# Wide small products, another load order and a later low-weight split ahead of the first step of a gated residual kernel

## What was changed

The products of v, count, a and the sum of a get 128 moving columns: their 8 columns are repeated 16 times by a broadcast access pattern (`wide`), and the results are read from the first 8. Their order becomes v, count, a, bias row, sum of a, then x of batch 0 turned. Wo is loaded second instead of third, and wg2 ahead of x of batch 1. The low part of the weights is made in step 0 on VectorE, after the second pair of gains, instead of before step 0; ScalarE no longer waits for the second half of the turned x before it makes the high part.

```diff
--- before.py
+++ after.py
@@ -248,13 +248,13 @@
         def _(sp):
 
             sp.dma_start(wv_sb[:].rearrange("p k e -> p (k e)"), wv).then_inc(s_wv, 16)
+            sp.dma_start(wo_sb[:].rearrange("p k e -> p (k e)"), wo).then_inc(s_wo, 16)
             sp.dma_start(consts_sb[:], consts).then_inc(s_consts, 16)
-            sp.dma_start(wo_sb[:].rearrange("p k e -> p (k e)"), wo).then_inc(s_wo, 16)
             sp.dma_start(x_sb[:, 0], x_v[0]).then_inc(x_loaded[0], 16)
             sp.dma_start(wg_a[:].rearrange("p k e -> p (k e)"), wga).then_inc(s_wga, 16)
             sp.dma_start(wg_x[:, :, 0:D], wgx.rearrange("p (k e) -> p k e", k=KB)).then_inc(s_wgx, 16)
+            sp.dma_start(wg2_sb[:], wg2.to_broadcast([P, D])).then_inc(s_wg2, 16)
             sp.dma_start(x_sb[:, 1], x_v[1]).then_inc(x_loaded[1], 16)
-            sp.dma_start(wg2_sb[:], wg2.to_broadcast([P, D])).then_inc(s_wg2, 16)
 
 
             sp.wait_ge(x_loaded[0], 16)
@@ -382,7 +382,6 @@
             act.wait_ge(gain_ready, 1)
             evacuate(0, 0, xT[:, 0, 0])
             act.wait_ge(half_ready, 1)
-            act.wait_ge(first_k1_ready, 1)
             act.wait_ge(s_wgx, 16)
             act.wait_ge(cov_ready, 1)
             nc.scalar.activation(wg_hi[:], wg_x[:, 0], ACT.Copy).then_inc(wg_hi_ready, 1)
@@ -500,7 +499,7 @@
             def per_partition(c):
                 return cols_sb[:, c:c + KB].unsqueeze(2).unsqueeze(3).to_broadcast([P, KB, P // LO, BATCH])
 
-            v_psum = e_bank[1][:, 0:KB * BATCH].rearrange("p (k n) -> p k n", k=KB)
+            v_psum = e_bank[1][:, 0:KB * P].rearrange("p (k n) -> p k n", k=KB)[:, :, 0:BATCH]
             nc.vector.tensor_tensor(lanes(v_lanes), both(v_psum), per_partition(C_BV), ALU.add).then_inc(v_lanes_ready, 1)
 
             dve.wait_ge(count_ready, 1)
@@ -515,7 +514,7 @@
                 lanes(row_lanes, GAMMA_ROW, 2),
                 cols_sb[:, C_GAMMA:C_GAMMA + 2 * KB].rearrange("p (c k) -> p k c", c=2).unsqueeze(2).to_broadcast([P, KB, P // LO, 2])).then_inc(row_lanes_ready, 1)
 
-            a_psum = e_bank[2][:, 0:KB * BATCH].rearrange("p (k n) -> p k n", k=KB)
+            a_psum = e_bank[2][:, 0:KB * P].rearrange("p (k n) -> p k n", k=KB)[:, :, 0:BATCH]
             aT = a_lanes[:, :, 0:BATCH]
             dve.wait_ge(aT_ready, 1)
             nc.vector.tensor_tensor(lanes(a_lanes), both(a_psum), per_partition(C_BO), ALU.add).then_inc(a_lanes_ready, 1)
@@ -539,9 +538,6 @@
             dve.wait_ge(bias_psum, 1)
             split(bias_parts, h_bank[1][:, 0:D]).then_inc(bias_parts_ready, 1)
 
-            dve.wait_ge(wg_hi_ready, 1)
-            nc.vector.tensor_tensor(wg_lo[:], wg_x[:, 0], wg_hi[:].bitcast(f32), ALU.subtract).then_inc(wg_lo_ready, 1)
-
             dve.wait_ge(rows_psum, 1)
             split(row_parts, e_bank[3][:, 0:D]).then_inc(row_parts_ready, 1)
             dve.wait_ge(ss_a_psum, 1)
@@ -566,6 +562,11 @@
 
                     dve.wait_ge(xg_psum, n + 1)
                     nc.vector.tensor_copy(xg_gain[:, 2 * n:2 * n + 2].rearrange("p b d -> p (b d)"), gain_bank[n][:]).then_inc(xg_gain_ready, 1)
+
+                def low_weights():
+
+                    dve.wait_ge(wg_hi_ready, 1)
+                    nc.vector.tensor_tensor(wg_lo[:], wg_x[:, 0], wg_hi[:].bitcast(f32), ALU.subtract).then_inc(wg_lo_ready, 1)
 
                 def bracket_rows(i):
 
@@ -660,6 +661,7 @@
                         low_part()
                     if first:
                         x_gains(1)
+                        low_weights()
                     logit(2)
                     if s == LAST:
                         rows_split(s - 1)
@@ -689,28 +691,38 @@
 
             warm_up(WARM_UP)
 
-            pe.wait_ge(keep_ready, 1)
-            for k in range(KB):
-                last = mm(e_bank[0][:, 0:P], ones_b[:], keep_b[:, k].unsqueeze(1).to_broadcast([P, P // BATCH, BATCH]), start=(k == 0), stop=(k == KB - 1))
-            last.then_inc(count_ready, 1)
+            def wide(ap):
+                return ap.unsqueeze(1).to_broadcast([P, P // BATCH, BATCH])
 
             pe.wait_ge(s_wv, 16)
             pe.wait_ge(s_cols, 16)
             for e in range(KB):
                 for k in range(KB):
-                    last = mm(e_bank[1][:, e * BATCH:(e + 1) * BATCH], wv_sb[:, k, e * P:(e + 1) * P], cond[:, k],
+                    last = mm(e_bank[1][:, e * P:(e + 1) * P], wv_sb[:, k, e * P:(e + 1) * P], wide(cond[:, k]),
                               start=(k == 0), stop=(k == KB - 1))
             last.then_inc(v_ready, 1)
-            pe.wait_ge(s_row, 16)
-            mm(h_bank[1][:, 0:D], lane_ones, bg1_row, start=True, stop=False)
+
+            pe.wait_ge(keep_ready, 1)
+            for k in range(KB):
+                last = mm(e_bank[0][:, 0:P], ones_b[:], wide(keep_b[:, k]), start=(k == 0), stop=(k == KB - 1))
+            last.then_inc(count_ready, 1)
 
             pe.wait_ge(s_wo, 16)
             pe.wait_ge(v_lanes_ready, 1)
             for e in range(KB):
                 for k in range(KB):
-                    last = mm(e_bank[2][:, e * BATCH:(e + 1) * BATCH], wo_sb[:, k, e * P:(e + 1) * P], v_lanes[:, k, 0:BATCH],
+                    last = mm(e_bank[2][:, e * P:(e + 1) * P], wo_sb[:, k, e * P:(e + 1) * P], wide(v_lanes[:, k, 0:BATCH]),
                               start=(k == 0), stop=(k == KB - 1))
             last.then_inc(aT_ready, 1)
+
+            pe.wait_ge(s_row, 16)
+            mm(h_bank[1][:, 0:D], lane_ones, bg1_row, start=True, stop=False)
+
+            pe.wait_ge(a_lanes_ready, 1)
+            pe.wait_ge(cleared, 2)
+            for k in range(KB):
+                last = mm(e_bank[1][:, 0:P], ones[:], wide(a_lanes[:, k, 0:BATCH]), start=(k == 0), stop=(k == KB - 1))
+            last.then_inc(a_sum_ready, 1)
 
             def turn_block(slot, k):
 
@@ -723,13 +735,6 @@
             pe.wait_ge(x_loaded[0], 16)
             for k in range(KB):
                 turn_block(0, k)
-
-            pe.wait_ge(a_lanes_ready, 1)
-            pe.wait_ge(cleared, 2)
-            for k in range(KB):
-                last = mm(e_bank[1][:, 0:BATCH], ones[:], a_lanes[:, k, 0:BATCH], start=(k == 0), stop=(k == KB - 1))
-            last.then_inc(a_sum_ready, 1)
-
 
             pe.wait_ge(s_wga, 16)
             for k in range(KB):
```

## The computation

```python
mask = (cond < 0.8)                        # per batch and dimension; one index forced on if a row is all zero
x = x + mask[:, None, :] * x
v = cond @ Wv.T + bv
attn = v @ Wo.T + bo                       # (8, 256), the same for all tokens of a batch
gate_in = concatenate([x, broadcast(attn)], axis=-1)
h1 = gelu(gate_in @ Wg1.T + bg1)
g = sigmoid(h1 @ Wg2.T + bg2)
fused = g * attn + (1 - g) * x
out = x + layernorm(fused) * gamma + beta
```

## The kernel as it stood

| what | value |
|---|---|
| time, median of 2 runs | 75.82 us (75.66 to 75.98) |
| profiled execution: its time / its span | 74.95 us / 73.2 us |
| mean granted TensorE clock | 0.945 |
| busy: TensorE / VectorE / ScalarE / GpSimd | 90% / 67% / 69% / 52% |
| chain that ended last, share of TensorE | 72% |
| share of DMA in that chain (the load of Wo) | 7% |

### Profiler output for the unedited kernel

One profiled execution on the slowest core, in us unless ns is written; L12 is line 12 of the kernel. 1 busy time (PEld: TensorE's weight loads), 2 busy tenths in 40 slices (PEclk: granted clock), 3 DMA queues, 4 the chain that ended last, 5 costly groups with the idle time before them and its releaser, 6 DMA issues.

```text
span 73.2 us, 1544 instructions
## 1 busy us (share of the span) xinstructions
PE 65.7 (90%) x459; PEld 59.4 (81%) x459; DVE 48.9 (67%) x206; ACT 50.5 (69%) x175; POOL 38.4 (52%) x78
## 2 busy tenths in 40 slices
PE   4995999999997999999999999999999999957910
PEld 4973996899996799999999999999999988846600
DVE  0073117678678938987896997898789699593320
ACT  0760032078899599989989989998998955932430
POOL 7300000003996993995696599299569656028000
PEclk9999555699999999999999999999999999999996
DMA  0979981000002932527607715542400700613225
GB/s 9 293 215 365 406 252 69 0 0 2 9 0 40 383 155 65 226 99 224 258 2 287 219 67 235 150 193 101 195 0 0 287 4 4 280 64 141 88 85 202
DMA packets 3890, 10.38 MB, mean 142 GB/s; under 512 B 549, under 2 KB 1066, under 8 KB 3882
## 3 DMA queue, kind: packets, MB, share of 16 engines
q1 hardware_dynamic: 3592, 10.01, 38.5%
q10 hardware_dynamic: 290, 0.28, 1.1%
HBM read 6.09 MB, written 4.20 MB: 141 GB/s over the span
## 4 chain that ended last, share of the span: by engine, by line
PE 72%; ACT 8%; DMA 7%; issue 3%; POOL 2%; DVE 2%; SPq 1%; POOLq 0%
PE bank L795 33%; PE bank L718 10%; PE bank L818 9%; DMA wo_sb<-in_wo 7%; PE bank L845 5%; PE bank L802 5%; ACT junk_a L402 3%; PE bank L736 3%; PE bank L711 2%; PE bank L837 2%; ACT bank L396 2%; PE bank L852 2%; POOL rs L319 1%; DVE ln_rhs L573 1%; PE bank L730 1%
## 5 line engine op out<-in xcount | busy, mean ns | idle before, releaser
L306 POOL TENSOR_TENSOR xg<-x_sb,xg_gain 128x1024 f32<-128x1024 f32 x8 | 18.9, 2371 | 15.1 <-DVE xg_gain L568 15.1
L795 PE MATMUL bank<-wg_x,xT 128*128 128x266 f32 x72 | 22.5, 405 | 0.5 <-DVE z L555 0.5
L555 DVE CUSTOM_DVE_ANT_0 junk_v<-bank,wg_sb 128x256 f32<-128x256 f32 x32 | 13.4, 419 | 6.1 <-ACT bank L396 5.9
L402 ACT ACTIVATE junk_a<-bank,stat 128x256 f32<-128x256 f32 x32 | 14.9, 468 | 0.7 <-PE bank L818 0.7
L795 PE MATMUL bank<-wg_hi,xT_hi 128*128 128x266 f32 x28 | 13.5, 482 | 0.0
L583 DVE SCALAR_TENSOR_TENSOR xg<-xg,pt,bank 128x256 f32<-128x256 f32 x30 | 13.0, 475 | 0.6 <-PE bank L845 0.6
L795 PEld LDWEIGHTS bank<-wg_x,xT 128*128 128x128 f32 x72 | 11.8, 199 | 1.8 <-DVE z L555 0.9
L376 ACT ACTIVATE xT<-bank,gain 128x512 f32<-128x512 f32 x15 | 10.3, 684 | 3.8 <-PE bank L718 3.8
L396 ACT ACTIVATE bank<-bank 128x256 f32<-128x256 f32 x32 | 12.2, 382 | 0.0
L319 POOL TENSOR_TENSOR rs<-ve,minus_half 128x4 f32<-128x4 f32 x8 | 8.3, 1037 | 6.3 <-DVE ve L621 6.3
L718 PE MATMUL bank<-consts_sb,x_sb 128*128 128x128 f32 x64 | 10.3, 291 | 0.0
(11 more groups left out here) (101 smaller groups left out, 105.5 us busy)
## 6 DMA issues: line engine op xcount, KB each, us to landing
x_sb<-in_x SPq DMA_DIRECT2D x8, 512.0 KB, 3.8
out<-xg SPq DMA_DIRECT2D x6, 512.0 KB, 2.6
out<-xg SPq DMA_DIRECT2D x3, 256.0 KB, 2.0
xg_gain<-late_gain_rows SPq DMA_DIRECT2D x1, 512.0 KB, 4.4
wv_sb<-in_wv SPq DMA_DIRECT2D x1, 256.0 KB, 2.9
wo_sb<-in_wo SPq DMA_DIRECT2D x1, 256.0 KB, 5.0
wg_a<-in_wga SPq DMA_DIRECT2D x1, 256.0 KB, 5.9
wg_x<-in_wgx SPq DMA_DIRECT2D x1, 256.0 KB, 6.2
```

The lines of the kernel that those rows point to most:

```text
L306: pool.tensor_tensor(xg[:, b], x_sb[:, x_slot(b, u)], xg_gain[:, b:b + 1].to_broadcast([P, TILES, D]), ALU.mult).then_inc(xg_ready, 1)
L402: nc.scalar.activation(junk_a[:, u, i], e_pair(b, u, i // 2)[:, (i % 2) * D:(i % 2 + 1) * D], ACT.Square, bias=stat[:, u, i, BATCH:BATCH + ...
L555: nc.vector.tensor_tensor_reduce(junk_v[:, i], h_bank[i % 2][:, 0:D], wg2_sb[:], 1.0, 0.0, ALU.mult, ALU.add, accum_out=z[:, u, i:i + 1]). ...
L795: mm(h_bank[i % 2][:, 0:GATE_COLS], x1, w, start=(n == 0), stop=False)
```

## Measured

New time over old: 0.963, so faster.

| | before | changed |
|---|---|---|
| time, median | 75.44 us (75.01 to 76.89, 10 executions) | 72.89 us (72.02 to 77.03, 11 executions) |
| ratio | | 0.963, 95% interval 0.958 to 0.968 |
| profiled execution: its time / its span | 74.95 / 73.2 us | 73.65 / 71.9 us |
| mean granted TensorE clock | 0.945 | 0.979 |
| busy: TensorE / VectorE / ScalarE / GpSimd | 90% / 67% / 69% / 52% | 88% / 69% / 70% / 54% |

The change is 2.5 us faster. The ratio leaves disturbed executions out; each kernel here also has executions whose time is some microseconds off, and the experiments show what TensorE's clock has to do with it.

The account below looks back on a forecast made before the run. Before step 0 the kernel was taken as bound by TensorE, mostly at its lower clock. Shorter products (3.0 us) and Wo's earlier landing (0.2 us) gave about 3.1 us: 72.7 us, range 71.6 to 75.0.

Parts of the forecast that it names:

- a gain of 3.1 us ahead of step 0: Before step 0: products at full clock and Wo's earlier landing save about 3.1 us, which should reach the end.
- the bias product: Before step 0: at full clock it goes from 1.91 to about 0.87 us, estimated from a full-clock gate.
- Widening is nearly free at full clock: Small products before step 0: 128 columns cost no more than 8, which are held by weight loads; 0.11 us per turn.
- The terms of the sum: Before step 0, if the clock stays full: four shorter pieces of TensorE work save 3.0 us together.
- The turn: Turn of x0 before step 0: at full clock it goes from 1.81 to 0.88 us.
- The first gate: Before step 0: at full clock it goes from 1.72 to 0.90 us; copying out x0 may hold it by 0.2.
- The sum of a: Before step 0: at full clock it goes from 0.66 to about 0.45 us.
- A pause for x of batch 0 ahead of its turn: Between a's sum and x0's turn: TensorE waits for x0, there only at about 7.88 us.
- the earlier load of Wo: Before a's products: Wo lands 1.2 us earlier, but the wait for x0 leaves only 0.2 us of gain.
- The low weights cost nothing: Moved to where VectorE has about half a microsecond before TensorE needs z; nothing counted for them.
- The strongest way to the other side: Clock still falls in the pause for x0 and stays low into step 0, doubling dense products: about 76.5 us.

## Afterwards

### Why the prediction was right

The forecast was 72.7 us, from a gain of 3.1 us ahead of step 0 that reaches the end; measured were 72.89 us in the median, 2.55 us below before. The path was right, TensorE's clock at its higher level ahead of step 0. That the number came so close is in part luck: the forecast counted from 75.8 us for the kernel before, which took 75.44 in ten executions, and misses in its terms cancel each other.

**The main cause of the gain is TensorE's clock, which stays at or returns to its higher level with the 128 moving columns.** Before the change it was at 0.5 of full from about 7 to 14 us, and the turn of x of batch 0, the bias product and the first gate took 1.81, 1.91 and 1.72 us. After it they took 0.87, 0.87 and 1.14 us at a granted clock of 1.00. With the 128 columns alone, on the kernel before, the first turn behind the first bias row moved from 15.01 to 12.88 us, and the median was 73.23 beside 75.23 us. There v's products still ran at the lower level (1.81 us) and a's behind them at the higher (1.09 us). With all else changed and only the 8 columns put back, the median was 74.41 beside the 72.50 of the changed kernel; its trace also began with a slow v (1.85 us), but a took 1.85 us as well and the level stayed low until about 15.5 us. From an equal, high clock at the start (60 warm-up products instead of 26) the kernel with 8 columns saw the clock fall in six of twelve executions, with times up to 77.81 us, and the one with 128 columns in none of four, at 74.08 to 74.92 us. By the Trainium skill, "TensorE: Matmul & The Clock Gate", section "What's actually happening", the lower level is the default and activity releases it. The traces agree in that the level rose while TensorE worked, between v and a. With 60 warm-up products and 8 columns TensorE was busy for all of 10 to 12 us and yet stood at 0.50.

**What the median contains.** The kernel before also has quick executions, 72.98 to 73.89 us, in 6 of 31, and none of them fell among the ten of the comparison. Beside one of 73.63 us the three quick ones of the changed kernel took 72.11 to 72.78, a gain of 0.9 to 1.5 us. Over all kernels with 26 warm-up products, times of 74.9 us or more came in 28 of 37 executions where v, a and the sum had 8 columns, and in 4 of 23 where they had 128. So much of the 2.55 us is that the long executions become rarer. For most of these executions no trace shows which products were slow.

**Widening is nearly free at full clock: right for the products, open for the kernel.** v's eight products, of 8 columns in the kernel before and of 128 in the changed one:

```profile
4.14 1.01 PE L701 MATMUL bank<-cols_sb,wv_sb 128*128 128x8 f32 x8
3.88 1.16 PE L701 MATMUL bank<-cols_sb,wv_sb 128*128 128x128 f32 x8
```

With 60 warm-up products, however, the executions with 8 columns whose clock held took 73.39 to 73.89 us and those with 128 columns 74.08 to 74.92. That is more than the 0.15 us of v explain, and no trace shows of what.

**The terms of the sum.** The turn was forecast at 0.88 and took 0.87 us, the bias product 0.87 and 0.87. The first gate was forecast at 0.90 and took 1.14, because the 0.90 is a chain's figure for a gate that follows other products without a pause, and this one starts after one. The sum of a was forecast at 0.45 and took 0.64: its weight load stood idle for 0.33 us until VectorE had a. Those two terms were 0.4 us too good together. a's own products were given no gain, and went from 1.49 to 1.13 us. That is 0.36 us the other way, by luck.

**A pause for x of batch 0 ahead of its turn: wrong.** The prediction let the turn wait for x at about 7.88 us, and so gave the earlier load of Wo only 0.2 us. There was no pause: a, the bias row, the sum and the turn followed each other (5.74, 6.87, 7.50, 8.14 us in the trace of the changed kernel whose last store was not late). In the kernel before, a begins later and takes longer:

```profile
6.64 1.49 PE L711 MATMUL bank<-v_lanes,wo_sb 128*128 128x8 f32 x8 [0.86 <-DMA wo_sb<-in_wo]
```

So a began 0.90 us earlier without the wait for Wo. But the bias row, which ran during that wait before, now takes 0.62 us behind a, and 0.3 us are left. The 0.2 us forecast were near this, for another reason. The same chain gives the whole: the mark, the start of the turn behind the first bias row, came from 15.01 to 11.93 us, 3.1 us. Of these, 2.9 us are shorter products of a, the turn, the bias product and the first gate. No run has the load order alone; order and loads together, between two traces that both began with a slow v, brought the mark from 12.88 to 12.43 us.

**The low weights cost nothing: wrong.** The prediction saw half a microsecond of room on VectorE in step 0 and a subtraction of 0.44 us. In step 0 GpSimd is multiplying x, and the subtraction took 1.19 us. TensorE waited for the logit behind it, and the part of the span behind the first bias row grew from 58.2 to 58.5 us. With only the low weights made early again the subtraction took 0.44 us and that part was 58.2 us again. This 0.3 us is what separates the 3.1 us gained ahead of step 0 from the 2.8 us that reach the end (spans of 73.2 and 70.4 us). The Trainium skill, "SBUF — State Buffer", section "Who interferes with whom", says that a VectorE instruction with both inputs in SBUF contends with a GpSimd instruction that reads SBUF; the trace agrees: both inputs of this subtraction are SBUF tiles, it ran 0.75 us longer, and the two GpSimd products beside it took 4.89 us instead of 4.70.

**The strongest way to the other side, about 76.5 us with the clock low into step 0.** Times of that size did turn up: 75.99, 77.03 and 76.80 us among 15 executions of the changed kernel. No trace of it shows one. A trace of the same kernel with 8 columns, at 77.65 us, has all products before 15.5 us at the low level. Whether the changed kernel's three are the same is open.

**Open as well:** what differs between executions, so that v runs at the low level in some (1.88 us) and at the high one in others (1.13 us), and why one 8-column execution keeps its clock and the next does not.

### To carry to other kernels

Small dependent products at the head of a kernel can cost more through the clock of what comes behind them than by their own time, as here. Look at the granted clock of the stretch behind them and at the durations of equal products there. If the clock is low while TensorE counts as busy, try more moving columns; here 128 instead of 8 made v's products 0.15 us longer and went with a turn, a bias product and a first gate that took 2.88 us together instead of 5.44. Before moving an operation, ask what the other engines do in its new place: VectorE work with both inputs in SBUF grew from 0.44 to 1.19 us beside a GpSimd product. To compare kernels whose clock differs from execution to execution, split the span at a mark and compare the parts, and count how often each level of time comes.

### What the runs showed of the hardware beyond expectation

- The same kernel has several levels of time that go with its clock. With 60 warm-up products and 8 columns it took 73.4 to 73.9 us at a mean clock of 1.0 and, in five executions, 77.4 to 77.8 us near 0.946. The kernel before took 72.98 to 73.89 us at 0.967 to 0.976 in five of 14 executions, and mostly 75 us and more in the others.
- The recorded clock can be wrong. In the execution of 77.65 us, 12 to 14 us is recorded as 1.00, while a turn of eight products took 1.80 us instead of 0.87. The Trainium skill, "TensorE: Matmul & The Clock Gate", section "Seeing it yourself", warns that these records were seen to be unreliable; the durations of equal products are the check.
- The clock that v finds is not fixed by the 26 warm-up products: in kernels that are equal up to there, the same eight products took 1.88 us in one trace and 1.13 in another, starting at 3.95 and 4.13 us.
